# The last maps' four VectorE operations at one place of an expert slot, or at four

### What does this kernel compute?

```python
x = x + _L0_conv_ref(_gn(x), ...)
x = x + _L1_conv_ref(_gn(x), ...)     # (wts * [b1, b2, b3]).sum(): the last maps
t = _to_tokens(x)
t = t + _L2_attn_ref(_ln_t(t), ...)   # windowed gated mean
t = t + _L2_ffn_ref(_ln_t(t), ...)    # 8 experts, top 2, 64 -> 256 -> 64, gelu
t = t + _L3_attn_ref(_ln_t(t), ...)   # causal softmax scan
t = t + _L3_ffn_ref(_ln_t(t), ...)
```

### What was edited?

In the five expert slots with a group, the four parts of `last_maps` (the sum of two gates, the product with the normalized input, the addition to X, and the two scalar_tensor_tensor that add the third branch) no longer stand together ahead of `project_sum`. The first stands behind `multiply(1)`, the second ahead of `multiply(2)`, the third ahead of `gates_end`, and the last behind `multiply(3)`, at the end of the slot. Groups 0 to 2 stay as they are.

```diff
-            def last_maps(g):
-
+            def last_maps(g, part=None):
+
+                if g is None:
+                    return
                 lo, hi = 2 * g, 2 * g + 2
                 both = maps_of(branches[g])
-                own.did(dve.tensor_tensor(both, rows_of(gcw, lo, hi), cols_of(ghc, lo, hi), ALU.add))
-                v(f"v_{g}")
-                own.did(dve.tensor_tensor(both, both, maps_of(xn, lo, hi), ALU.mult))
-                v(f"vx_{g}")
-                own.did(dve.tensor_tensor(maps_of(X, lo, hi), maps_of(X, lo, hi), both, ALU.add))
+                if part in (None, 0):
+                    own.did(dve.tensor_tensor(both, rows_of(gcw, lo, hi), cols_of(ghc, lo, hi), ALU.add))
+                if part in (None, 1):
+                    v(f"v_{g}")
+                    own.did(dve.tensor_tensor(both, both, maps_of(xn, lo, hi), ALU.mult))
+                if part in (None, 2):
+                    v(f"vx_{g}")
+                    own.did(dve.tensor_tensor(maps_of(X, lo, hi), maps_of(X, lo, hi), both, ALU.add))
+                if part not in (None, 3):
+                    return
                 v(f"vs_{g}")
                 for bp in range(lo, hi):
                     own.did(dve.scalar_tensor_tensor(X[:, bp, :], ...
...
-                if isinstance(t.k, int) and (t.slot, t.k) in MAPS_AT[1:]:
-                    last_maps(MAPS_AT.index((t.slot, t.k)))
+                group = MAPS_AT.index((t.slot, t.k)) if isinstance(t.k, int) and (t.slot, t.k) in MAPS_AT[1:] else None
+                if group is not None and group < 3:
+                    last_maps(group)
+                    group = None
                 project_sum()
                 multiply(1)
+                last_maps(group, 0)
                 route_first()
                 score()
                 maxima()
...
+                last_maps(group, 1)
                 multiply(2)
                 end()
...
                     norm_stats()
                     norm_variance()
+                last_maps(group, 2)
                 gates_end()
                 gated()
                 exponentials()
                 multiply(3)
+                last_maps(group, 3)
```

### What did one profiled run look like?

One profiled execution on the slowest core, in us unless ns is written; L12 is line 12 of the kernel. 1 busy time (PEld: TensorE's weight loads), 2 busy tenths in 40 slices (PEclk: granted clock), 3 DMA queues, 4 the chain that ended last, 5 costly groups with the idle time before them and its releaser, 6 DMA issues.

```text
span 772.7 us, 13688 instructions
## 1 busy us (share of the span) xinstructions
PE 707.3 (92%) x3287; PEld 421.7 (55%) x3287; DVE 585.2 (76%) x2214; ACT 528.0 (68%) x1107; POOL 266.3 (34%) x416
## 2 busy tenths in 40 slices
PE   4489667899899999999999999999999999999996
PEld 4378445455454555555555555555555555555553
DVE  6695678788878878787878787878787878888432
ACT  0051013877777787878788878787878788888873
POOL 4115022132333434343434343434343433333421
PEclk9899776999999999999999999999999999999999
DMA  7900000000000000000000000000000000000000
GB/s 197 227 18 1 1 0 0 1 0 2 1 1 0 1 8 0 9 1 7 0 7 0 7 0 7 0 7 0 7 0 7 0 8 0 8 1 7 8 8 14
DMA packets 10248, 11.06 MB, mean 14 GB/s; under 512 B 6304, under 2 KB 8992, under 8 KB 10016
## 3 DMA queue, kind: packets, MB, share of 16 engines
q1 hardware_dynamic: 9840, 9.63, 5.3%
q10 hardware_dynamic: 368, 0.97, 0.5%
HBM read 8.50 MB, written 2.10 MB: 14 GB/s over the span
## 4 chain that ended last, share of the span: by engine, by line
PE 52%; DVE 22%; ACT 11%; issue 10%; POOL 3%; DMA 1%; ACTq 0%; DVEq 0%; POOLq 0%
PE ps L882 20%; PE ps L836 10%; PE ps L837 8%; ACT bands L640 4%; ACT wsf L602 3%; DVE ts_l L1291 2%; PE ps L741 2%; PE ps L873 2%; PE ps L938 2%; PE ps L902 2%; ACT ts_l L632 1%; ACT rT L674 1%; DVE nst_B L1249 1%; PE ps L963 1%; POOL nrs_B L470 1%
## 5 line engine op out<-in xcount | busy, mean ns | idle before, releaser
L602 ACT ACTIVATE wsf<-ps,b1s 128x512 f32<-128x512 f32 x512 | 331.1, 689 | 96.1 <-PE ps L837 94.1
L882 PE MATMUL ps<-wsf,w 128*64 128x512 f32 x1024 | 248.8, 606 | 1.3 <-DVE bands L1228 1.0
L1228 DVE SCALAR_TENSOR_TENSOR bands<-ps,b2s,bands 128x512 f32<-128x512 f32 x128 | 95.8, 749 | 52.3 <-PE ps L882 50.1
L462 POOL TENSOR_TENSOR gxn<-gxn,bands 128x512 f32<-128x512 f32 x64 | 82.1, 1282 | 122.7 <-DVE T L1493 65.8
L882 PEld LDWEIGHTS ps<-wsf,w 128*64 128x64 f32 x1024 | 62.9, 136 | 99.4 <-issue 83.2
L836 PE MATMUL ps<-ts_pa,wsx 128*128 128x512 f32 x256 | 108.2, 423 | 0.4 <-ACT wsf L602 0.4
L836 PE MATMUL ps<-ts_pb,wsx 128*128 128x512 f32 x256 | 107.5, 420 | 0.0
L837 PE MATMUL ps<-ts_pa,wsx 128*128 128x512 f32 x256 | 101.7, 397 | 0.0
L837 PE MATMUL ps<-ts_pb,wsx 128*128 128x512 f32 x256 | 101.2, 395 | 0.0
L488 POOL TENSOR_TENSOR bands<-bands 128x32 f32<-128x32 f32 x32 | 8.2, 257 | 230.2 <-DVE rs L1355 230.2
L836 PEld LDWEIGHTS ps<-ts_pa,wsx 128*128 128x128 f32 x256 | 48.7, 190 | 55.7 <-ACT wsf L602 32.3
(11 more groups left out here) (229 smaller groups left out, 1128.2 us busy)
## 6 DMA issues: line engine op xcount, KB each, us to landing
wsf<-ws SPq DMA_DIRECT2D x2, 1092.0 KB, 13.7
X<-x SPq DMA_DIRECT2D x4, 512.0 KB, 7.7
out<-gxn SPq DMA_DIRECT2D x16, 128.0 KB, 1.7
bands<-taps SPq DMA_DIRECT2D x2, 496.0 KB, 9.4
mix<-sel_img ACTq DMA_DIRECT2D x1, 512.0 KB, 4.9
w<-w2a SPq DMA_DIRECT2D x1, 512.0 KB, 16.0
w<-w2b SPq DMA_DIRECT2D x1, 512.0 KB, 15.7
mhw<-hw_rows SPq DMA_DIRECT2D x16, 32.0 KB, 13.0
```

Source lines behind the costliest of these rows:

```text
L462: pool.tensor_tensor(yT[:], prod[:, 0, :] if p == 1 else yT[:], prod[:, p % 2, :], ALU.add).then_inc(added, 1)
L602: act.activation(hid[:, e // 2 % 2, e % 2, c, :], hps[e % 2][:, c, :], ACT.Gelu, bias=b1s[:, t.main[0], 2 * e + c:2 * e + c + 1]).then_inc ...
L882: m = pe.matmul(yps[h * D:(h + 1) * D, :], w2[layer][:, 2 * p + h, c, :], hid[:, p % 2, h, c, :], start=(c == 0), stop=(c == NC2 - 1))
L1228: dve.scalar_tensor_tensor(prod[:, q % 2, :], yps, b2s[:, ff, q:q + 1], wb[:, q % 2, :], ALU.add, ALU.mult).then_inc(scaled, 1)
```

### How fast was the old version?

| | us |
|---|---|
| median of three runs | 775.2 (773.73 to 776.05) |
| profiled execution, its own time | 775.2 |
| its span | 772.7 |
| TensorE busy | 707.3 (92%) |
| VectorE busy | 585.2 (76%) |
| ScalarE busy | 528.0 (68%) |
| GpSimd busy | 266.3 (34%) |

### Did it help?

The edit cost 2.5% of the run time.

The changed kernel takes 796.68 us, the median of five runs, against 775.81 us for the kernel before, also of five. The ratio is 1.0248, with a 95% interval of 1.0224 to 1.0272: slower by about 19 us. (The two medians lie 20.9 us apart, a ratio of 1.0269, inside the same interval.) The profiled execution took 797.36 us with a span of 794.6 us; of before, 775.2 and 772.7.

What follows compares the result with a forecast made beforehand. TensorE was taken to bound the expert slots. The 775.2 us before, plus 13.6 us of late transposes net of gains and 6.5 us for slow matmuls after the boundary waits, gave 795 us, range 785 to 803.

Steps and rivals of the forecast that it cites:

- The waits inside the slots: TensorE's waits for VectorE in five expert slots, 6.7 us; spreading the parts should take nearly all of that away.
- VectorE's work is moved, not removed: VectorE ends the slot about where before, the group's last operations at its end; TensorE's transposes wait, idle 4 to 5 us.
- 13.6 us net of the gains: Lateness of TensorE's transposes over the five slots against before: about 3.8, 3.5, 2.8, 0.7 and 2.8 us.
- the 8.7 us of gains: Inside the five slots: TensorE's waits of 6.7 us and about 2 us of slow matmuls, nearly all to go.
- One slot's delay doesn't shorten the next one's: At the next slot's start VectorE has slack, waiting for ScalarE, so each of the five boundary delays stays.
- The clock: Idle TensorE at each boundary leads to slow matmuls: an estimated 1.3 us for each of five, 6.5 us.
- The way to the other side: VectorE ends each slot before TensorE's last matmuls; only the 8.7 us of waits go: 766.5 us; faster given 0.06.

### Why was the prediction right in its cause and in the time, and where it missed?

The main cause of the outcome is TensorE's wait for the group's last operation. TensorE transposes the group first thing in the next slot; the change puts the group's end behind `multiply(3)`, which had been the last operation of VectorE's slot; and TensorE is through with its slot about 4 us earlier. In the changed trace these five waits are 20.7 us. With the last two of the four parts put right behind `multiply(2)`, and the first two left spread, they fell to 0.8 us, and the kernel took 775.87 us against 777.09 before, a ratio of 0.9983 (0.9962 to 1.0004). With only the last part late and the other three where they were, it took 794.77 us, a ratio of 1.0223 against 1.0248 for the whole change. With the last part right behind the third, the five waits were 12.6 us, and it took 788.60 us.

- The waits inside the slots go. The prediction read them as 6.7 us in all. That held: 0.2 us of them is left.
- VectorE's work is moved, not removed, so the group ends where VectorE's slot ends, and TensorE stands idle for 4 to 5 us at each of the five boundaries. That held: the waits measured 3.93 to 4.59 us. For the third slot a wait from about 194 to 197.9 had been forecast, 3.9 us, and 3.93 were measured. Over the five slots the forecast was 22.3 us (13.6 us net of the gains, and the 8.7 us of gains); 20.7 us were measured. Less the 6.5 us by which the waits inside the slots shrank, TensorE's idle time grew by 14.2 us. The next slot's expert matmuls, which do not read the group at all, wait behind its transposes. The Trainium skill, "PSUM — Partial Sum Buffer", section "Engine vs sequencer instructions", says that matmuls start and complete in program order; the trace agrees, since at the end of slot A0 the expert matmuls on tokens that were ready more than 10 us earlier start at 159.33, right behind the transposes at 158.57.
- One slot's delay doesn't shorten the next one's, since VectorE waits for ScalarE at the start of a slot. The outcome held, but not for that reason. VectorE's waits for ScalarE stayed as they were (1.06 and 0.5 us in slot B0 on both sides); what is new is that it waits 3.9 to 5.3 us for TensorE's late matmuls early in the next slot. So both engines shift together, and the boundary waits are about the same five times.
- The clock. Here the size was off: the prediction put 1.3 us on each boundary, 6.5 us in all. TensorE's busy time in the stretch grew by 6.8 us. Of this, 0.7 us arose in slot A0 ahead of the first of the five waits (20.56 us busy against 19.88), and the slow stretch of before that had gone made up for 1.7 us (4.75 us at a granted clock of 0.65); so behind the five waits it is 7.8 us, about 1.6 us for each. With the waits filled with matmuls whose results nobody uses, which kept the granted clock up, the ratio fell from 1.0248 to 1.0147, again 7.8 us. The clock was priced too low and the waits a little too high, and the two nearly cancel: that 795 us came so close to the 796.68 measured is in part luck.
- The way to the other side was priced wrongly. By it, a VectorE that ended in time would have brought 766.5 us, the 8.7 us of waits and slow matmuls saved. The run with the last two parts early had the group ready in time and took 775.87 us: the waits came back in another place, as 3.3 us for `multiply(3)` and 4.4 us for the gates' product (1.10, 1.48 and 1.81 us in three slots). In that run VectorE did something later in the slot that TensorE needed within some 3 us of the next slot's start; and its last two operations on the group took 0.9 us a slot longer than elsewhere, beside an addition of GpSimd.

By the ratios, the loss of 19.2 us (1.0248) falls into 7.8 us that filling the waits gave back and 11.4 us that it left; the second is what remains and no measurement of its own. The traces of the two kernels give a split that does not rest on that run: of 20.95 us more in the five slots and the start of the sixth, 14.2 are idle time and 6.8 busy time of TensorE.

Why the clock stayed up behind waits of 3.33 and 3.40 us, with only the last part late, and fell behind waits of 2.3 to 2.9 us, with the last part right behind the third, is open.

### What carries over to other kernels?

Before work of an engine is moved to a later place in its stream, look at where its consumer stands in the other engine's stream: if that engine takes it in program order ahead of work that doesn't need it, the result's end, not the producer's idle time, sets the price. Look for slack at the end of the slot before operations are spread over it: here VectorE ran without a gap up to that end, so a wait that was removed came back somewhere else. Price a new wait of TensorE with the slower matmuls that follow it; here they were two fifths of the loss.

### What did the hardware show that was not expected?

Whether the clock fell behind a wait was not told by the wait's length alone. With only the last part late, TensorE waited 2.88, 3.40, 3.33, 3.23 and 3.32 us at the five boundaries. Behind the second and third, in this kernel's windows from the start of the transposes, the clock stayed up; behind the shorter fourth it fell:

```profile
180.30:186.00 5.70, 5.67 (x30) 3.74 (x31) 2.03 (x8) 4.78 (x10) 1.08 (x2) 1.00 0.02 4
204.20:209.50 5.30, 5.28 (x25) 3.24 (x26) 1.99 (x10) 4.54 (x10) 1.31 (x2) 1.00 0.01 3
230.80:235.50 4.70, 4.69 (x21) 4.05 (x21) 0.85 (x4) 3.04 (x5) 0.02 (x1) 0.71 0.00 0
```

With the last part right behind the third, the waits were 2.34 to 2.91 us, and the clock fell behind every one. This is the first, on TensorE's timeline; matmuls start 0.43 us apart, soon after the transposes:

```profile
157.09 0.66 PE L825 MATMUL ps<-cst,X 128*128 128x128 f32 x4 [2.34 <-DVE X L1195]
157.50 0.54 PE L836 MATMUL ps<-ts_pb,wsx 128*128 128x512 f32 x1
157.84 0.63 PE L837 MATMUL ps<-ts_pb,wsx 128*128 128x512 f32 x1
158.26 0.63 PE L836 MATMUL ps<-ts_pb,wsx 128*128 128x512 f32 x1
```

So the clock alone may set two executions of one kernel some microseconds apart: the profiled execution of the kernel with only the last part late took 791.92 us at a mean clock of 0.962, its other three 794.0 to 795.73 us at 0.951 to 0.955. The waits of those three are not on record, so that the clock is the whole difference is not shown.
